# Both parities of core get an arm of their own that holds the same program

**Profile.** One profiled execution on the slowest core, in us unless ns is written; L12 is line 12 of the kernel. 1 busy time (PEld: TensorE's weight loads), 2 busy tenths in 40 slices (PEclk: granted clock), 3 DMA queues, 4 the chain that ended last, 5 costly groups with the idle time before them and its releaser, 6 DMA issues.

```text
span 292.3 us, 7370 instructions; the slowest of 8 cores (291.2 to 292.3 us)
## 1 busy us (share of the span) xinstructions
PE 278.6 (95%) x1941; PEld 263.1 (90%) x1941; DVE 227.6 (78%) x619; ACT 121.9 (42%) x282; POOL 169.9 (58%) x334
## 2 busy tenths in 40 slices
PE   8899999899999999999999999999999999999993
PEld 7799769899999999998998999999999887699872
DVE  0887668899896787897796886788987787886665
ACT  2457865733325315405215204204141486665341
POOL 2468987789878768845845844545212108670074
PEclk9999999999999999999999999999999999999998
DMA  6998012000000000000000000000000000010101
GB/s 123 327 252 314 8 65 82 0 3 2 2 1 2 1 2 1 2 0 1 3 0 2 2 0 3 2 1 1 2 0 3 1 0 2 1 38 1 38 18 56
DMA packets 4456, 9.98 MB, mean 34 GB/s; under 512 B 704, under 2 KB 1856, under 8 KB 4288
## 3 DMA queue, kind: packets, MB, share of 16 engines
q1 hardware_dynamic: 4416, 9.52, 10.5%
HBM read 8.47 MB, written 1.05 MB: 33 GB/s over the span
## 4 chain that ended last, share of the span: by engine, by line
PE 77%; DVE 10%; issue 7%; POOL 3%; ACT 1%; DVEq 1%; POOLq 0%; ACTq 0%
PE b_X L108 32%; PE b_F L108 15%; PE c_S L108 5%; PE a_qp L108 4%; PE a_kvp L615 3%; DVE x L1865 2%; PE c_T L1898 2%; PE c_Y L108 2%; PE a_qp L657 2%; PE b_X L1513 2%; DVE c_cmax L1827 2%; PE b_X L1515 1%; PE b_X L1514 1%; POOL x L1772 1%; PE a_misc L650 1%
## 5 line engine op out<-in xcount | busy, mean ns | idle before, releaser
L108 PE MATMUL b_X<-w_lo,b_h2T_hi 128*128 128x384 f32 x224 | 71.3, 318 | 0.0
L108 PE MATMUL b_X<-w_hi,b_h2T_hi 128*128 128x384 f32 x224 | 69.2, 309 | 0.0
L108 PE MATMUL b_X<-w_hi,b_h2T_lo 128*128 128x384 f32 x224 | 68.9, 308 | 0.0
L1399 DVE SCALAR_TENSOR_TENSOR b_acc<-b_X,b_mask,b_acc 128x384 f32<-128x384 f32 x112 | 59.2, 547 | 10.4 <-PE b_X L108 8.0
L108 PEld LDWEIGHTS b_X<-w_lo,b_h2T_hi 128*128 128x128 f32 x224 | 42.1, 188 | 1.2 <-issue 0.8
L108 PEld LDWEIGHTS b_X<-w_hi,b_h2T_hi 128*128 128x128 f32 x224 | 42.2, 188 | 0.2
L108 PEld LDWEIGHTS b_X<-w_hi,b_h2T_lo 128*128 128x128 f32 x224 | 42.1, 188 | 0.0
L1772 POOL TENSOR_TENSOR x<-x,c_term 128x256 f32<-128x256 f32 x24 | 17.7, 739 | 21.9 <-ACT c_term L1812 19.1
L1193 ACT ACTIVATE b_expo<-b_gated 128x16 f32<-128x16 f32 x8 | 1.7, 217 | 45.9 <-DVE b_gated L1378 45.9
L1036 POOL TENSOR_TENSOR b_rstd<-b_ve,minus_half 128x2 f32<-128x2 f32 x24 | 17.7, 736 | 3.6
L1034 POOL TENSOR_SCALAR b_ve<-b_mv 128x2 f32<-128x2 f32 x24 | 5.4, 225 | 21.1 <-DVE b_mv L1283 20.0
(11 more groups left out here) (295 smaller groups left out, 874.2 us busy)
## 6 DMA issues: line engine op xcount, KB each, us to landing
raw_early<-Wkvq SPq DMA_DIRECT2D x4, 384.0 KB, 15.7
w_raw<-Wkvq SPq DMA_DIRECT2D x4, 384.0 KB, 17.0
x<-x_in SPq DMA_DIRECT2D x4, 256.0 KB, 6.1
x<-x_in SPq DMA_DIRECT2D x2, 512.0 KB, 7.6
wo_raw<-Wo SPq DMA_DIRECT2D x1, 1024.0 KB, 5.9
out<-x SPq DMA_DIRECT2D x3, 256.0 KB, 2.5
wo_raw<-W SPq DMA_DIRECT2D x1, 512.0 KB, 9.4
a_w_raw<-W SPq DMA_DIRECT2D x1, 512.0 KB, 12.4
```

Of the source, the lines that this page charges most:

```text
L108: last = eng.matmul(out, a, b, start=(begin and i == 0), stop=(end and i == n - 1))
L1399: dve.scalar_tensor_tensor(out=acc[:, b % 2, i, 0:w], in0=expert_bank(k)[:, 0:w], scalar=mask[:, b % 2, i, e:e + 1], in1=acc[:, b % 2, i, ...
```

**Starting point.**

| what | value |
|---|---|
| time, median of 3 runs | 294.37 us (294.06 to 295.85) |
| profiled execution, span of the slowest core (core 2) | 292.3 us |
| spans of the eight cores | 291.2 to 292.3 us |
| instructions in the span | 7370 |
| TensorE matmul busy | 278.6 us (95%) |
| VectorE / ScalarE / GpSimd busy | 227.6 / 121.9 / 169.9 us |
| granted TensorE clock, core 2 | 0.996 |

**Reference program.**

```python
x = L0_attn_x                                   # (4, 2048, 256)
x = x + _L0_attn_ref(_layernorm(x), Wq, Wm, W1, W2, g1, b1, g2, b2)
x = x + _L0_ffn_ref(_layernorm(x), sim_matrix, gates, q_proj, k_proj, v_proj, o_proj)

# _L0_attn_ref: linear attention of 8 heads, then an MLP
q = (x @ Wq).reshape(B, L, H, d)
feat = elu(q) + 1.0
KV = einsum('nshd,nshv->nhdv', feat, q / L)
Z = 1.0 / (einsum('nlhd,nhd->nlh', feat, feat.sum(axis=1)) + ATTN_EPS)
msg = (einsum('nlhd,nhdv,nlh->nlhv', feat, KV, Z) * L).reshape(B, L, D) @ Wm
x = x + _layernorm(msg, g1, b1)
return x + _layernorm(relu(msg @ W1) @ W2, g2, b2)

# _L0_ffn_ref: 8 experts, causal attention of one head of 128
logits = xn @ sn - sigmoid(gates)
mask, routing_weights = ...                     # relu(logits) > 0, else the top 2; softmax over them
q = einsum('tc,ecd,te->td', x, q_proj, m)       # k and v in the same way
attn_out = softmax(causal(q @ k.T / sqrt(D))) @ v
return einsum('td,edc,te->tc', attn_out, o_proj, m * routing_weights)
```

**Modification.** Each engine's block reads the core's number into a register, takes it modulo 2 and branches. Both arms hold the calls of all three stages' functions for that engine, so the code of each engine lies in memory twice, and each core executes one of the two copies. The order of steps, the waits, the tiles and the data are the same in both.

```diff
@@ -2016,32 +2016,36 @@
             stages = [stage1(nc, t, sems), stage2(nc, t, sems)]
         stages.append(stage3(nc, t, sems))
 
+        def by_role(engine, name):
+
+            with engine.If(engine.snap(engine.partition_id()) % 2 == 0):
+                for stage in stages:
+                    stage[name](engine)
+            with engine.Else():
+                for stage in stages:
+                    stage[name](engine)
+
         with nc.Block() as block:
 
             @block.sync
             def _(sp):
-                for stage in stages:
-                    stage["sync"](sp)
+                by_role(sp, "sync")
 
             @block.gpsimd
             def _(pool):
-                for stage in stages:
-                    stage["gpsimd"](pool)
+                by_role(pool, "gpsimd")
 
             @block.vector
             def _(dve):
-                for stage in stages:
-                    stage["vector"](dve)
+                by_role(dve, "vector")
 
             @block.scalar
             def _(act):
-                for stage in stages:
-                    stage["scalar"](act)
+                by_role(act, "scalar")
 
             @block.tensor
             def _(pe):
-                for stage in stages:
-                    stage["tensor"](pe)
+                by_role(pe, "tensor")
 
     return nc
```

**Forecast.** The prediction took TensorE, busy 95% of the span, as the bound, with the change acting only at start and end. It summed 294.4 + 2 (read) + 1 (jump) to about 297.4 us and predicted 297.5 us, 8 times in 10 between 295.4 and 300.5.

**Effect.** Change in run time: +2.0%.

| | before | after |
|---|---|---|
| time, median (range) | 294.24 us (294.06 to 295.85) | 300.64 us (300.11 to 301.84) |
| ratio after / before | | 1.0203, 95% interval 1.0163 to 1.0243 |
| spans of even cores, profiled execution | 291.2 to 292.3 us | 296.7, 295.2, 296.1, 296.0 us (cores 0, 2, 4, 6) |
| spans of odd cores, profiled execution | 291.6 to 292.3 us | 299.1, 299.8, 298.5, 300.2 us (cores 1, 3, 5, 7) |

The time rose by 6.4 us. The eight cores, alike before, fell into two groups: the even ones, which run the first arm, are about 4 us longer, the odd ones, which run the second, about 7 us. Over four executions the means are 296.21 and 298.73 us, and the slowest core, an odd one, sets the time; time less longest span is 1.6 us in each of them.

The account below looks back on a forecast made before the run.

Parts of the forecast that it names:

- The heavier rival: Reads of the core's number cost more and fetching stalls after each jump, giving 300.5 us; no separate chance stated.
- The read at 2 us: At the start, all five engines read and compare the core's number before issuing anything: 1 to 2.5 us, say 2.
- TensorE has until 10.43 us: At odd cores' start, TensorE's jump leaves fetched code, but its first real product is only due at 10.43 us.
- The jump at 1 us: At odd cores' start, jumping over the first arm puts 1 us on the path; one packet of code takes 1.1 us.
- SyncE's jump cheap, as its code is short: At odd cores' start, SyncE's program is 28 issues and some waits, a few KB, so its jump can be cheap.
- The end of the first arm at 0.5 us: On even cores the last store's flight of about 1.9 us covers most of the end jump; 0.5 us or so remains.
- Nothing added in between: Between start and end, code streams as before, so nothing is added there.

**Why the prediction had the direction and half the size.**

The prediction gave 297.5 us, from 295.4 to 300.5 us, and slower as the likelier side. The kernel became slower, by 6.4 us instead of 3.1 us: 300.64 us lies 0.14 us above the range. The heavier rival, dearer reads and a stalled fetch after each jump, had 300.5 us, but it too was right by half: the stalls came, while the reads were cheaper than priced.

**The main cause.** The odd cores jump over the first arm at the start, and the code behind the jump isn't there: GpSimd and above all TensorE stand still until it has been fetched. With both arms in memory but all eight cores sent into the first, the kernel took 297.64 us, and odd cores were as fast as even ones. With the read and no branch it took 295.82 us. So of the 6.4 us, 1.5 us are the read and the rest, 4.9 us, the odd cores' jump. The even cores, which jump at the end, are some 2.5 us shorter and don't set the time; if the odd cores' jump were free they would, at some 298 us (an estimate from their spans of up to 296.7 us and the 1.6 us between span and time). Mean spans of the odd cores, over four executions each and seven of the kernel before, show which engine pays:

| kernel | odd cores, mean span | step |
|---|---|---|
| before | 291.81 us | |
| read alone, no branch | 293.54 us | 1.7 us, the read |
| arms on all engines but TensorE | 294.77 us | 1.2 us net, jumps of the other four |
| arms on all, TensorE's second arm 68 instructions further on | 296.74 us | 2.0 us, TensorE's first fetch |
| the change | 298.73 us | 2.0 us, TensorE's second fetch |

The 1.2 us is what is left of 2.5 us by which the first product comes later, as 1.5 us come back afterwards (last point below). The same gain is in all three kernels from there down, so the two steps of 2.0 us are free of it.

The Trainium skill, "Runtime: NRT & Kernel Launch", section "Instruction fetch mechanics", says that a taken branch whose target isn't in the current window of code has to wait for a DMA fetch, an instruction fetch stall. The trace agrees: TensorE's branch took 4.31 to 5.05 us where it was taken at the start and 0.09 us where it was not.

Point by point:

- **The read at 2 us: held, a little high.** It is two loads one after the other, 0.84 and 0.50 us on GpSimd of an odd core, and SyncE's first issue moved from 1.06 to between 2.6 and 2.9 us. Alone it cost 1.5 us of the time.
- **"TensorE has until 10.43 us" for its jump: wrong, and the step that failed.** The prediction took the path at the start to run through SyncE's load of Wq, and TensorE to be free to wait for code until its first real product at 10.43 us. The row of the VectorE step that it read as waiting for the load names TensorE as the releaser (a_misc, L663). In TensorE's program 14 warm-up matmuls stand ahead of that product, then the centring of Wq, 14 more, and the first transposes. The chain of waits of the kernel before, at the start of core 7, had it plainly:

```profile
1.05 0.21 POOL ones L316
1.27 0.14 issue
1.40 3.33 PE a_qp L657 x14
4.73 1.44 PE a_misc L663 x4
6.17 1.56 PE a_qp L657 x14
7.73 0.45 PE a_misc L593 x4
```

  From 1.40 to 8.18 us the chain is TensorE alone, and the load of Wq, issued at 1.06 us, is not in it. What makes TensorE start late makes the first product late; there was no slack to hide a fetch in.
- **The jump at 1 us: mis-sized.** The prediction priced a fetch at 1.1 us, the time that one block's packet takes. An engine waits much longer than the packet lasts: GpSimd 2.8 to 3.1 us, TensorE 4.3 to 5.1 us for its branch. On core 7 TensorE's packet started at least 1.1 us after the branch and took 1.37 us, and the branch ended at least 1.3 us after that; what fills the rest of the wait stays open. And one fetch was not enough. The block that holds the start of TensorE's second arm ran out after 27 matmuls, and TensorE stood still for another 1.1 to 2.2 us. With that arm 68 instructions further on in memory the second stop was gone, and odd cores were 2.0 us shorter.
- **SyncE's jump cheap, as its code is short: held.** On odd cores SyncE issued its first load at 2.63 to 2.80 us, on even ones at 2.65 to 2.92 us; at the arm's end its jump took 0.5 us. That the short code is the reason was not tried.
- **The end of the first arm at 0.5 us: too small, and without effect on the time.** With all cores in the first arm the kernel took 1.8 us more than with the read alone. VectorE's jump does hide behind the last store, as forecast. But the store's release came after 2.4 to 3.0 us instead of 1.9, and SyncE's jump of 0.5 us follows it. The even cores had 2.5 us to spare beside the odd ones.
- **Nothing added in between: not quite.** From the first product to the last VectorE step's start, even core 0 went from 279.10 to 280.28 us, odd core 1 from 279.08 to 277.86 us, and the other cores of either kind lie within 0.3 us of these. The odd cores get back part of a late start. Both shifts are as large where TensorE has no arms (280.1 and 277.8 us), so they don't hang on TensorE's jump; their cause stays open.

**What to carry to other kernels.**

A branch on the core's number cost TensorE 0.09 us here where it wasn't taken, and 3.7 to 5.1 us where it was: price it for each engine by how long that engine stands still, and ask which engine opens the chain of waits. Leave the engine at the head of the chain, here TensorE, without arms where its code is the same in both: that alone brought the ratio from 1.0203 to 1.0114, a time of 297.56 us. Where arms are needed, it should help to jump where the engine waits for data anyway, which no kernel here tried; and remember that the first arm has a jump at its end, beside the last store.

**What the runs showed of the hardware.**

On an odd core code came to TensorE in packets of 16 KB (20 packets, 0.33 MB) and to the other engines in packets of 8 KB (28 packets, 0.23 MB); with TensorE's arms taken out, only the first count fell, to 17. In straight code TensorE's fetches were ahead of need: in the kernel before, its longest wait for nothing that the profile shows was 0.3 us once it had begun. After a jump the next block was not ahead: on core 7 its packet started 8 to 9 us after the first one, and TensorE ran 27 matmuls of its second arm and stopped. With the arm 68 instructions further on the next packet started no earlier (12.0 to 13.5 us on the odd cores, against 12.5 to 14.0 us), but the code at hand lasted until then.

A wait that is long fulfilled wasn't free on TensorE: 68 of them, put behind its last matmul, took 7.3 us, 0.11 us each.

On core 7 TensorE's clock fell behind its second stop; on core 1, with a stop of 2.20 us against 2.09 us, it did not. The stretches of core 7 (us, busy times and counts of PE, PEld, DVE, ACT, POOL, granted clock, DMA share, GB/s):

```profile
13.00:16.00 3.00, 0.91 (x6) 0.71 (x5) 1.59 (x6) 0.63 (x1) 1.42 (x4) 0.91 0.97 352
16.00:20.00 4.00, 3.06 (x17) 2.69 (x17) 1.34 (x3) 1.19 (x2) 0.44 (x9) 0.64 1.01 249
```

A mean of 0.64 is in part the lower of the two levels, 1.2 GHz. The nine matmuls behind the stop took 2.28 us on core 7 and 1.27 us on core 1, and that 1.0 us made core 7 the slowest of that execution, at 300.2 us; the odd cores without it had 298.5 to 299.8 us.
